# Graph attention: the gates' first matmuls two sums earlier, and the transposed one-hot matrices ahead of the first addition

**Trace summary.** How to read it: one execution, slowest core, us unless ns; L and a number is a source line. 1 busy time by engine, 2 the same in 40 slices (tenths; PEclk the granted TensorE clock), 3 DMA queues, 4 the chain that set the end, 5 groups by cost and what they waited for, 6 DMA issues and landing times. The chain is left out here.

```text
span 8110.3 us, 163341 instructions
## 1 busy us (share of the span) xinstructions
PE 6536.1 (81%) x31398; PEld 4618.5 (57%) x31401; DVE 5813.2 (72%) x16890; ACT 4537.1 (56%) x14218; POOL 5348.2 (66%) x5301
## 2 busy tenths in 40 slices
PE   0579989889889759998898889408888888888879
PEld 0446656556556535656565556206666666666668
DVE  4577777777777767787787777777666666666633
ACT  0467777878777557787878787542222222222222
POOL 1177777777777377777777777427777777777711
PEclk9878888888888878888888888659999999999989
DMA  2556666666665545555555555555555555555533
GB/s 56 167 155 183 179 182 179 182 181 180 182 181 157 162 132 157 155 158 156 158 154 159 155 157 157 173 184 158 163 155 156 163 154 157 162 155 157 164 110 110
DMA packets 814564, 1286.17 MB, mean 159 GB/s; under 512 B 458756, under 2 KB 548664, under 8 KB 812922
## 3 DMA queue, kind: packets, MB, share of 16 engines
q0 software_dynamic: 266736, 753.44, 32.2%
q1 hardware_dynamic: 547690, 532.08, 21.7%
q10 hardware_dynamic: 80, 0.02, 0.0%
HBM read 1088.41 MB, written 249.36 MB: 165 GB/s over the span
## 5 line engine op out<-in xcount | busy, mean ns | idle before, releaser
L1204 POOL DMA_INDIRECT attend_G<-table,attend_index x3392 | 3459.4, 1020 | 1164.8 <-issue 821.5
L1345 ACT ACTIVATE attend_G<-attend_G 128x64 f32<-128x64 f32 x9984 | 2446.7, 337 | 6.8
L1253 PE MATMUL attend_psP<-attend_G,attend_hot 128*128 128x260 f32 x6656 | 2261.4, 457 | 133.0 <-DVE all_acc L1459 65.1
L1752 POOL DMA_INDIRECT messages_G<-h,messages_index x1696 | 1734.3, 1023 | 567.7 <-issue 434.3
L1253 PEld LDWEIGHTS attend_psP<-attend_G,attend_hot 128*128 128x128 f32 x6656 | 1252.0, 211 | 589.8 <-DVE all_acc L1459 235.5
L1459 DVE TENSOR_TENSOR all_acc<-all_acc,attend_psP 128x260 f32 x3120 | 1305.6, 418 | 158.2 <-PE attend_psP L1253 47.3
L1806 PE MATMUL messages_psP<-messages_G,messages_hot 128*128 128x256 f32 x3328 | 883.9, 395 | 85.0 <-DVE all_acc L1905 83.7
L1843 ACT ACTIVATE messages_gate<-messages_psG 128x512 f32<-128x512 f32 x416 | 248.4, 597 | 1086.2 <-PE messages_psG L1798 1086.2
L1798 PE MATMUL messages_psG<-messages_W,messages_hidden 128*128 128x256 f32 x3328 | 851.6, 386 | 0.0
L1905 DVE TENSOR_TENSOR all_acc<-all_acc,messages_psP 128x256 f32 x1664 | 694.6, 417 | 205.7 <-DVE messages_G L1887 85.8
L1281 PE MATMUL attend_psH<-attend_V,attend_hidden 128*128 128x256 f32 x3328 | 833.7, 380 | 0.0
(11 more groups left out here) (256 smaller groups left out, 8297.7 us busy)
## 6 DMA issues: line engine op xcount, KB each, us to landing
gates<-attend_gate SPq DMA_DIRECT2D x214, 512.0 KB, 3.2
attend_local_b<-local_row SPq DMA_DIRECT2D x212, 512.0 KB
messages_early<-gates SPq DMA_DIRECT2D x212, 512.0 KB
attend_G<-table,attend_index POOLq DMA_INDIRECT x3392
attr<-in_edge_attr_dram SPq DMA_DIRECT2D x96, 512.0 KB, 6.4
attend_rbf<-attr SPq DMA_DIRECT2D x848, 32.0 KB
messages_G<-h,messages_index POOLq DMA_INDIRECT x1696
messages_rbf<-attr SPq DMA_DIRECT2D x848, 32.0 KB
```

Of the source, the lines that this page charges most:

```text
L1204: pool.indirect_dma_start(G[:, p, u, :], None, M.table, bass.IndirectOffsetOnAxis(index[:, p, u:u + 1], 0))\
L1253: pe.matmul(psP[:, u % BANKS, 0:ROW], hot[:, p, u, :], G[:, p, u, :], start=True, stop=True).then_inc(summed, 1)
L1345: ins = act.activation(row, row, ACT.Copy, scale=G[:, p, u, h * HW + D:h * HW + HW])
L1752: pool.indirect_dma_start(G[:, p, u, :], None, M.h3, bass.IndirectOffsetOnAxis(index[:, p, u:u + 1], 0))\
```

**Timings so far.**

| what | value |
|---|---|
| median of 3 runs | 8126.38 us (8107.14 to 8137.39) |
| profiled execution | 8112.04 us, span 8110.3 us |
| TensorE matmul (PE) busy | 6536.1 us, 81% |
| VectorE (DVE) busy | 5813.2 us, 72% |
| ScalarE (ACT) busy | 4537.1 us, 56% |
| GpSimd (POOL) busy | 5348.2 us, 66% |
| granted TensorE clock, mean | 0.89 |

**Task.**

```python
def gat_conv(h, src, dst, W, al, ar, residual):      # H = 4 heads of D = 64
    feat = (h @ W).reshape(N, H, D)
    el = jnp.sum(feat * al, axis=-1)
    er = jnp.sum(feat * ar, axis=-1)
    e = jax.nn.leaky_relu(el[src] + er[dst], NEG_SLOPE)
    emax = jax.ops.segment_max(e, dst, num_segments=N)
    ex = jnp.exp(e - emax[dst])
    denom = jax.ops.segment_sum(ex, dst, num_segments=N)
    a = ex / denom[dst]
    msg = feat[src] * a[:, :, None]
    rst = jax.ops.segment_sum(msg, dst, num_segments=N)
...
    gate = jax.nn.sigmoid(jax.nn.silu(rbf @ W1 + b1) @ W2 + b2)
    msg = gate * h[src]
    aggr = jax.ops.segment_sum(msg, dst, num_segments=h.shape[0])
```

**Patch.** On TensorE `gate_first` is called behind the seventh sum of a block (u = 6), ahead of the step of `prepare` that follows that sum; it was called behind the ninth. On VectorE the copy that feeds it (`gate_copy`) moves from behind the sixth addition to behind the fifth. The first step of VectorE's `prepare`, which makes `hotT` and `through`, moves from behind the first addition of the block to ahead of it.

```diff
@@ TensorE
                         if u == 4:
                             gate_turn(i, p, j)
-                        if u == 8:
+                        if u == 6:
                             gate_first(i)
                         if u in after:
                             next(steps, None)
@@ VectorE
-            after, hot_after = {0, 4, 5, 6, 8, 10, 12, 14}, {1, 2, 3, 13}
+            after, hot_after = {4, 5, 6, 8, 10, 12, 14}, {1, 2, 3, 13}
             weigh_after = {7: OWN, 9: OWN + PAIR}
...
                     dve.load(regs, tile_r[0:1, bass.ds(i * U, U)])
+                    next(steps)
                     for u in range(U):
                         add(i, p, u)
-                        if u == 5:
+                        if u == 4:
                             gate_copy(i)
                         if u in weigh_after:
                             weigh(i, p, weigh_after[u])
```

**Forecast.** The prediction took GpSimd's gathers to fill most of each 21.4 us attention block; a net loss of 0.5 us over 208 blocks, 104 us, gave 8230 us, range 8110 to 8380 us.

**Effect.** New time over old: 1.0236, so slower.

The changed kernel takes 8314.19 us (median of 3 runs, 8307.83 to 8323.49) where the kernel before takes 8126.38 us. The ratio is 1.0236 with a 95% interval of 1.0201 to 1.0270, so it is slower by 188 us. The profiled execution has a span of 8312.5 us. A block in the stretch of 3200 to 4400 us now takes 22.3 us (1200 us for 861 gathers, 16 to a block), 0.87 us more than before, and 208 such blocks make 181 us: the time is lost in the attention layers.

What follows compares the result with a forecast made beforehand.

Steps and rivals of the forecast that it cites:

- The order: In attention blocks, gates' first matmuls delay the product of the ends some 2 us; 0.5 us a block, 104 us.
- The filled wait: Ahead of a block's first addition, making one-hot matrices fills VectorE's 1.5 us wait, gaining up to 1.05 us a block.
- The slack of the gathers: GpSimd's waits for sums leave some 0.46 us a block, 96 us, as the most faster other engines could win.
- The way to the other side: TensorE catches up after the ninth sum while the filled wait remains; up to 96 us faster, about 8050 us; chance 0.14.

**Why the prediction was right in its direction and where it was wrong.**

**The measured outcome.** The prediction said slower, 8230 us in a range of 8110 to 8380 us. The change made the kernel 188 us slower, 8126.38 to 8314.19 us: the direction and the range came true, the sum was 84 us short. The cause is the new place of the gates' first matmuls, ahead of the product of the ends, a small matmul of the weights' steps for which VectorE waits. It costs in two ways of about the same size. With ten matmuls a block added where TensorE otherwise waits, which hold TensorE's granted clock at or near 2.4 GHz in all three, the kernel before took 8021.9 us, the changed one 8119.8 us and the one with the gates moved alone 8100.0 us. So the new order costs 98 us at a held clock, 78 of them with the gates moved alone. The low clock costs 194 us in the changed kernel (8314.2 less 8119.8) and 104 us in the kernel before (8126.4 less 8021.9), 90 us more; 98 and 90 make the 188. The added matmuls are not free, and they left low stretches in some blocks of the kernel before (a mean clock of 0.98 in 3200 to 4400 us, up from 0.88 for 104 us less). By that rate the missing 0.02 is worth some 20 us, so the split is an estimate, good to some tens of us.

**The order.** The prediction said that the product of the ends comes some 2 us later, that the differences for which ScalarE waits come 1.6 us later (its own terms, 2.04 less 0.53 us, make 1.5), the next block about 1 us later, and that 0.5 us a block or 104 us are left of it, the rest hidden by the gathers. At a held clock the order costs 98 us, 0.47 us a block, so this term was right in its end. Its steps were not, and the agreement is in part luck. Counted from the first addition and averaged over the blocks of 3200 to 4400 us, the product of the ends starts at 7.80 us before and at 9.18 us with the gates moved alone, 1.4 us later and not 2: the 16 products behind the first matmuls shrank from 1.93 to 0.60 us, since their register operations run ahead meanwhile. The differences are ready at 15.97 and 16.74 us, 0.8 us later and not 1.6. With the clock held, the ends come 0.8 us later (7.89 and 8.66 us), the differences 0.5 us (15.64 and 16.18 us), and the block is 0.4 us longer (20.94 and 21.37 us): the delay was smaller than forecast, and the gathers hid only about 0.1 us of it.

**The step that failed in the sum.** The prediction took TensorE's durations as they stood and had no term for the granted clock. That the first matmuls moved also moved TensorE's waits, and with them the stretch at 1.2 GHz. In the kernel before, the low stretch falls around the first matmuls (from about 7 to 11 us of most blocks; they run from 9.1 to 11.1 us), where VectorE has other work. In the changed kernel it falls, in about every second block, on the late sums and the second matmuls, for which VectorE and ScalarE wait. From the differences to the last step of the weights a block took 3.40 us before, 5.04 us with the gates moved alone and 4.00 us with the whole change; with the clock held it was 3.2 us in all three. The kernel with the gates moved alone is the clear case: its clock was at 1.2 GHz from about 5 to 19 us of nearly every block of 23.9 us, it took 8614.9 us, and holding the clock gave 515 us back.

**The filled wait.** The prediction counted on up to 1.05 us a block from making the one-hot matrices in a wait of 1.5 us ahead of the first addition. That wait was no idle time to fill. VectorE's queue loads 16 registers there, 1.10 us, and the profile puts the wait down to the sum that had come meanwhile. With the matrices made first, the sum was no longer named and 61.3 us in 54 blocks stood ahead of them as issue. The matrices ran behind the load and only held back the first addition. Moved alone they gave 18 us (8111.35 against 8129.44 us), with the gates moved and the clock held they cost 20 us (8119.8 against 8100.0 us). With the gates moved and the clock left to itself they gave 301 us back (8614.9 to 8314.2 us): with them the clock was lowered twice in two blocks, for 3.4 us most times, and without them once in nearly every block for 13.7 us. The two parts of the change can't be summed from their single effects.

**The slack of the gathers.** The prediction gave 96 us as the most that faster engines could win, from GpSimd's waits for sums (96 us off 8126 us would be 8030 us, not the 8050 us that it gave). The kernel before with its clock held was 104 us faster than without, but not by this slack: GpSimd's waits for sums went from 1.56 to 1.51 us a block, while the mean gather shortened from 1004 to 977 ns, 0.43 us for 16 gathers of a block that became 0.5 us shorter. So the bound of 96 us counted on gathers that keep their length. What shortened them stays open.

**The way to the other side.** The prediction's strongest way to a gain was that TensorE catches up after the ninth sum. It did have less to do there, but it had to wait for VectorE's scans (85.5 us in 53 blocks, where it was 23.1 us in 56 before; 1.64 us in one block at 3328 us, where the clock fell 0.4 us behind the wait).

**Another place.** With the first matmuls one place further on, directly behind the product of the ends, and the copy that feeds them as early as in the changed kernel, the kernel took 8088.6 us against 8129.4 us, 0.9948 of the time. That is the plainest sign that the place, and not the earlier copy on VectorE, carries the cost.

**What to carry to other kernels.**

Work that is moved between two waits of TensorE moves its low-clock stretches as well; look at which work runs at 1.2 GHz in each part of a block, before and after, rather than at the mean clock. Where a loop waits in many short pieces, a few matmuls into an unused part of PSUM are a cheap test of how much of the time the clock holds, and here a gain by themselves. Before an idle time is counted as one to fill, look for a register load in that engine's queue: the profile's row names the data that came last, not the queue.

**What the runs showed of the hardware.**

- The granted clock fell with no long pause. In the kernel with the gates moved alone it went from 2.4 to 1.2 GHz after waits of 0.58 and 0.78 us and within a third one of 0.73 us, with work in between. The Trainium skill, TensorE: Matmul & The Clock Gate, section "A second HAM failure mode: psum-queue depth-cycling", says that short idles between groups of matmuls are enough to make the clock swing; this trace agrees.
- TensorE work that nobody needs made the kernel before 104 us faster (8126.4 to 8021.9 us).
- A load of 16 registers held VectorE's queue for 1.10 us in each block, with no entry among the busy times.
- 16 small products whose operands are addressed by registers took 1.9 us behind a short sum and 0.6 us behind 2 us of matmuls.
